# Second graph layer: VectorE's aggregate steps alternate with dot products of later tiles

## The chip, the cores and the metric

One Trainium2 (trn2) chip, one core of it. The metric is device time in microseconds of one execution. The profile is of one execution, taken by the hardware profiler; TensorE, VectorE, ScalarE, GpSimd and SyncE stand in it as PE, DVE, ACT, POOL and SP.

## What is computed

Two graph attention layers over 2048 nodes of width 512, each behind a layer norm with a ReLU and added to its input. The adjacency matrix is sparse (about two neighbours a node). The change touches the second layer alone:

```
q = h @ W_q.T + b_q;  k = h @ W_k.T + b_k;  v = h @ W_v.T + b_v
z = scale * (q @ k.T) * adj
z = where(z == 0, -10000, z)
out = relu(softmax(z, axis=1) @ v);   x = x + out
```

## The kernel before

The nodes are sorted by degree and lie in 16 tiles of 128 rows, `T` = 16. A tile has as many neighbour slots as its fullest row has neighbours (`SLOTS`): tiles 0 to 3 one, tile 4 none, 5 eight, 6, 8, 10, 12 and 14 two, 11, 13 and 15 three, 9 four, 7 five, 40 in all. A node without an edge, and every masked entry, gives all columns the same weight, so each output row is a base (the sum of all rows of h, times a factor of the tile, `e0`) plus a weighted sum of the rows of its neighbours.

Second layer, by engine, each in its own fixed order, with semaphores between them:

- **GpSimd** (`gather1`, L1293 to L1310) fetches the neighbours' rows of h from memory, one indirect DMA a slot, for the tiles in the order `SEQ1` (L82): 4, 0, 1, 2, 3, 6, 8, 10, 12, 14, 11, 13, 15, 9, 7, 5. Tile 5's eight come last. Each adds to the tile's semaphore `got[t]`. Behind them all it issues 16 scatters that add the results to the output (L1319).
- **VectorE** (L994 to L1091): `dot(t)` multiplies each fetched row with the tile's query and sums it, a score a slot (L1003). It waits once for all rows of the tile and for its query. `scores1(g)` and `normalise1(g)` do the softmax of a group of tiles; the groups (`PARTS`, L769) are 0 to 3; 6, 8, 10; 12, 14; 9, 11, 13, 15; 5, 7. `aggregate1(t)` adds weight times row to the base in place, an add a slot (L1044), each waiting for the add before it (`step`).
- **ScalarE** (L1188 to L1212) has a loop over k, the place in `SEQ1`: it copies the transposed tile for TensorE (L1199, `aT`), takes the exponentials of a group at the places of `EXP1_AT`, waits for a group's weights at those of `WEIGHTS_AT`, makes the bases listed in `BASES_AT` (L1173), and puts out the result of place k - 2 (L1180).
- **TensorE** (L1424 to L1464): `transposes1(k)` waits for the aggregate of place k; `products(k)` multiplies by W_v. The order is transposes of k, products of k - 1, transposes of k + 1, and so on.

Place numbers used below: 10 is tile 11, 11 is 13, 12 is 15, 13 is 9, 14 is 7, 15 is 5.

Of the kernel before, what the change touches and what calls it, by code (L numbers as in the profile page):

```python
# [6 lines left out]
ALU = mybir.AluOpType  # L7
# [23 lines left out]
TOP = 8  # L31
# [9 lines left out]
SLOTS = [sum(n > t for n in SLOT_TILES) for t in ORDER]  # L41
# [41 lines left out]
POS1 = {t: p for p, t in enumerate(SEQ1)}  # L83
ROW1 = {t: sum(SLOTS[i] for i in SEQ1[:p]) for p, t in enumerate(SEQ1)}
EXP1_AT = {2: 1, 4: 2, 8: 3, 11: 4}
BASES_AT = {0: (1, 2, 3), 1: (4,), 3: (5, 6, 7), 5: (8, 9), 9: (10, 11, 12), 10: (13,), 12: (14, 15)}
WEIGHTS_AT = {0: 1, 3: 2, 5: 3, 9: 4, 12: 5}
# [565 lines left out]
def sparse_layers(nc, v):  # L653
# [8 lines left out]
    with ctx:  # L662
# [3 lines left out]
        def sem(name):  # L666
            return ctx.enter_context(nc.semaphore("s_" + name))
# [89 lines left out]
        out_stored = sem("out_stored")  # L757
# [5 lines left out]
        hb = [h_t[:, 0, :], h_t[:, 1, :], spare[0], spare[1]]  # L763
# [37 lines left out]
        with block:  # L801
            @block.vector
            def _(dve):
# [192 lines left out]
                def dot(t):  # L996
                    dve.wait_ge(got[t], 32 * SLOTS[t])
                    dve.wait_ge(u_copied, U_NO[TURN[t]] + 1)
                    for s in range(SLOTS[t]):
                        dots[0] += 1  # L1000
                        if dots[0] > 2:
                            dve.wait_ge(dot_done, dots[0] - 2)
                        dve.tensor_tensor_reduce(junk[:, dots[0] % 2, :], u_all[:, t, 0:D], row(t, s), SCALE, 0.0,  # L1003
                                                 ALU.mult, ALU.add, z[:, t, s:s + 1]).then_inc(dot_done, 1)
# [33 lines left out]

                def aggregate1(t):
                    p = POS1[t]  # L1040
                    h = hb[p % 4]
                    dve.wait_ge(base_ready, p + 1)
                    for s in range(SLOTS[t]):
                        last = dve.scalar_tensor_tensor(h, row(t, s), z[:, t, s:s + 1], h, ALU.mult, ALU.add)  # L1044
                        if s < SLOTS[t] - 1:
                            step(last)
                        else:
                            last.then_inc(agg_ready, 1)
# [11 lines left out]
                for t in range(4):  # L1060
                    aggregate1(t)
                dot(8)
                dot(10)
# [4 lines left out]
                aggregate1(6)  # L1068
                dot(14)
                scores1(2)  # L1070
                aggregate1(8)
                normalise1(2)
                aggregate1(10)
                dot(11)
                dot(13)
                aggregate1(12)
                dot(15)
                dot(9)
                aggregate1(14)
# [3 lines left out]
                aggregate1(11)  # L1083
                dot(5)
                aggregate1(13)
                scores1(4)
                aggregate1(15)
                normalise1(4)
                aggregate1(9)
                aggregate1(7)  # L1090
                aggregate1(5)  # L1091

            @block.scalar
            def _(act):
# [100 lines left out]
                for k in range(T):  # L1195
                    act.wait_ge(a_tr, k + 1)
                    if k >= 2:
                        act.wait_ge(o_done, k - 1)
                    act.activation(aT[k % 2], bank[k % 2], ACT.Copy).then_inc(aT_done, 1)  # L1199
                    if k in EXP1_AT:  # L1200
                        exp_scores1(EXP1_AT[k])
                    if k in WEIGHTS_AT:
                        act.wait_ge(weights_ready, WEIGHTS_AT[k])
                    for p in BASES_AT.get(k, ()):
                        base_of(p)
                    if k == 0:
                        copy_u(15)
                    if k - 2 in BY_ACT:
                        output(k - 2)
# [589 lines left out]
```

## Time and profile before

| | us |
|---|---|
| median of 3 runs | 453.32 (452.29 to 454.43) |
| the profiled execution | 453.04 |
| its span, first to last instruction | 451.3 |

The page's first part gives busy time and share of the span by engine; the second cuts the span into 40 slices of 11.3 us, each digit the busy share in tenths (the clock that TensorE was granted in tenths of full speed). The second layer's part that the change touches fills about the last nine.

```profile
PE 392.1 (87%) x2070; PEld 279.3 (62%) x2070; DVE 369.5 (82%) x731; ACT 245.3 (54%) x511; POOL 256.9 (57%) x268
...
PE   6999999998699997999986997978998999968860
...
DVE  3999999986999999897799999689854568989900
ACT  5397777783999999772441442344433336243220
POOL 2335151321887856686786535883523777788740
PEclk9699999999999998999996999989999999989995
DMA  8999989710000023335655432763212667679951
```

### The profile page before, as it was taken

What the parts mean: (1) busy time and instruction counts of PE and PEld (TensorE: products, weight loads), DVE (VectorE), ACT (ScalarE), POOL (GpSimd) and SP (SyncE); (2) the same over time, 40 slices, a digit from 0 to 9 for tenths busy, and PEclk for the clock granted to TensorE, in tenths of its full rate; (3) what the DMA queues carried; (4) which work ended last, traced back from release to release, by engine and by line L of the source; (5) the groups of instructions that cost most, each with busy time, mean ns of one, the idle gap of its engine ahead of it and who ended that gap; (6) DMA issues with size and microseconds to landing.
All of it is one profiled execution on the core that took longest, in us unless ns stands there. A gap on an engine that the chain in (4) does not pass through costs nothing.

```text
span 451.3 us, 6256 instructions
## 1 busy us (share of the span) xinstructions
PE 392.1 (87%) x2070; PEld 279.3 (62%) x2070; DVE 369.5 (82%) x731; ACT 245.3 (54%) x511; POOL 256.9 (57%) x268
## 2 busy tenths in 40 slices
PE   6999999998699997999986997978998999968860
PEld 3887787786488886886553765645656855434430
DVE  3999999986999999897799999689854568989900
ACT  5397777783999999772441442344433336243220
POOL 2335151321887856686786535883523777788740
PEclk9699999999999998999996999989999999989995
DMA  8999989710000023335655432763212667679951
GB/s 316 388 376 352 327 301 357 267 54 25 4 6 6 8 46 82 87 105 156 223 161 152 155 96 82 204 198 129 94 47 93 190 205 199 202 172 131 119 70 19
DMA packets 26996, 70.02 MB, mean 155 GB/s; under 512 B 7892, under 2 KB 8148, under 8 KB 24788
## 3 DMA queue, kind: packets, MB, share of 16 engines
q0 software_dynamic: 13056, 38.45, 31.9%
q1 hardware_dynamic: 13904, 31.16, 19.1%
q8 instruction: 17, 0.28, 0.2%
q14 instruction: 15, 0.12, 0.1%
q10 hardware_dynamic: 4, 0.00, 0.0%
HBM read 52.47 MB, written 17.13 MB: 154 GB/s over the span
## 4 chain that ended last, share of the span: by engine, by line
POOL 29%; DVE 16%; issue 15%; PE 10%; DMA 1%; ACT 1%; DVEq 0%; POOLq 0%
POOL s_shared L1271 7%; PE psum L1349 6%; POOL s_shared L1300 5%; POOL out_dram L1284 4%; POOL s_shared L1252 3%; POOL s_rs L1282 3%; DVE s_shared L814 3%; DVE s_shared L812 3%; DVE s_shared L1044 3%; POOL s_x L1290 2%; POOL s_early L1300 2%; DVE s_shared L821 2%; PE psum L1450 2%; DVE s_x L828 2%; DVE h_t L1044 1%
## 5 line engine op out<-in xcount | busy, mean ns | idle before, releaser
L1101 ACT ACTIVATE s_shared<-psum,seq_all 128x320 bf16<-128x320 f32 x192 | 81.5, 567 | 7.2 <-PE psum L1349 5.2
L1349 PE MATMUL psum<-s_shared 128*128 128x198 bf16 x768 | 75.1, 254 | 10.5 <-POOL s_shared L1252 10.5
L1349 PEld LDWEIGHTS psum<-s_shared 128*128 128x128 bf16 x768 | 67.9, 98 | 18.3 <-POOL s_shared L1252 10.9
L563 PE MATMUL psum<-w_seq,hT 128*128 128x272 f32 x256 | 63.8, 404 | 0.4 <-ACT w_seq L424 0.4
L1371 PE MATMUL psum<-w_out,hT 128*128 128x512 f32 x128 | 61.6, 627 | 0.0
L563 PEld LDWEIGHTS psum<-w_seq,hT 128*128 128x128 f32 x256 | 49.3, 197 | 10.3 <-ACT w_seq L424 0.5
L1393 PE MATMUL psum<-w_qk,s_early 128*128 128x257 f32 x240 | 54.5, 379 | 0.0
L1393 PEld LDWEIGHTS psum<-w_qk,s_early 128*128 128x128 f32 x240 | 44.3, 189 | 6.0
L1271 POOL DMA_INDIRECT s_shared<-seq_dram,tab x30 | 37.5, 1249 | 11.3 <-issue 8.9
L1371 PEld LDWEIGHTS psum<-w_out,hT 128*128 128x128 f32 x128 | 26.3, 206 | 26.4 <-issue 25.5
L1252 POOL TENSOR_TENSOR s_shared<-s_shared 128x1056 f32<-128x1056 f32 x16 | 31.1, 1945 | 16.2 <-DVE s_shared L814 16.2
L282 POOL TENSOR_TENSOR rstd<-veps,power 128x1 f32<-128x1 f32 x16 | 8.9, 557 | 55.2 <-DVE veps L468 55.2
L480 DVE MAX8 near<-adj_ring 128x8 f32<-128x2048 f32 x16 | 36.6, 2285 | 0.6 <-DMA adj_ring<-in_adj_dram 0.6
L483 DVE FIND_INDEX8 tab<-near,adj_ring 128x8 uint32<-128x2048 f32 x16 | 36.6, 2285 | 0.0
L1282 POOL TENSOR_TENSOR s_rs<-s_ve,power 128x1 f32<-128x1 f32 x16 | 13.6, 849 | 39.1 <-DVE s_ve L916 39.0
L1319 POOL DMA_INDIRECT out_dram<-s_x,tab x16 | 28.0, 1747 | 10.8 <-ACT s_x L1180 7.2
L1152 ACT ACTIVATE h_t<-s_x,s_nm,s_rs 128x512 f32<-128x512 f32 x16 | 13.1, 816 | 35.9 <-DVE s_nm L923 35.9
L821 DVE TENSOR_SCALAR s_shared<-psum,neg_s 128x320 bf16<-128x320 f32 x64 | 30.7, 542 | 0.0
L380 ACT ACTIVATE squares<-adj_ring 128x2048 bf16<-128x2048 f32 x16 | 30.4, 1898 | 0.0
L1450 PE MATMUL psum<-wv_t,bout_bc 128*128 128x512 f32 x64 | 30.2, 617 | 0.0
L1300 POOL DMA_INDIRECT s_shared<-h_dram,s_near_rank x24 | 24.1, 1005 | 10.3 <-issue 7.0
L1450 PE MATMUL psum<-wv_t,hT 128*128 128x512 f32 x64 | 28.8, 592 | 0.0
(267 smaller groups left out, 741.8 us busy)
## 6 DMA issues: line engine op xcount, KB each, us to landing
adj_ring<-in_adj_dram SPq DMA_DIRECT2D x16, 1024.0 KB, 7.8
seq_dram<-seq_all POOLq DMA_DIRECT2D x16, 264.0 KB, 3.9
x_ring<-in_x_dram SPq DMA_DIRECT2D x16, 256.0 KB, 8.4
h_dram<-h_t SPq DMA_DIRECT2D x16, 256.0 KB, 2.3
w_seq<-in_L_gnn_W_seq_dram SPq DMA_DIRECT2D x1, 1024.0 KB, 5.7
w_q<-in_L_gnn_W_q_dram SPq DMA_DIRECT2D x1, 1024.0 KB, 13.4
w_k<-in_L_gnn_W_k_dram SPq DMA_DIRECT2D x1, 1024.0 KB, 16.9
w_v<-in_L_gnn_W_v_dram SPq DMA_DIRECT2D x1, 1024.0 KB, 10.9
```

The lines of the kernel that those rows point to most:

```text
L480: step(dve.max(near[:, t, :], adj_ring[:, t % AR, :]))
L483: dve.max_index(record[:, t, 0:TOP], near[:, t, :], adj_ring[:, t % AR, :]).then_inc(adj_searched, 1)
L563: last = pe.matmul(bank[2 + 2 * (t % 2) + i][:, 0:SX // 2], hT[:, t % 2, c * P:(c + 1) * P], w_seq[:, c, i * (SX // 2):(i + 1) * (SX // 2) ...
L821: last = dve.tensor_scalar(ind[i][:, j, PAD:], bank[6 + i][:, 0:LN], neg_s2[:, j - SIGNS, n:n + 1], 2.0, ALU.is_gt, ALU.mult)
L1101: last = act.activation(ind[i][:, j, PAD:], bank[4 + i][:, 0:LN], ACT.Sign, bias=seq_all[:, j, D + n:D + n + 1])
L1252: pool.tensor_tensor(split[i][:, :, 2, :], split[i][:, :, 1, :], top_half(split[i][:, :, 1, :]), ALU.subtract).then_inc(r2_done, 1)
L1271: pool.indirect_dma_start(G(t)[:, s, :], None, seq_dram[:, :], bass.IndirectOffsetOnAxis(tab[:, t, s:s + 1], 0)).then_inc(got[t], 16)
L1300: pool.indirect_dma_start(row(t, s), None, h1_dram[:, :], bass.IndirectOffsetOnAxis(near_rank[:, FIRST_SLOT[t] + s:FIRST_SLOT[t] + s + 1], ...
L1349: last = pe.matmul(acc(i)[:, k, 0:3 * W2], ind[i][:, j, k * P:(k + 1) * P], rhs.rearrange("p t w -> p (t w)"), start=(j == 0 and k != 1), ...
L1371: last = pe.matmul(bank[2 + k % 2], hidT[k % 2][:, c * P:(c + 1) * P], w_out[:, c, :], start=False, stop=(c == C - 1))
L1393: last = pe.matmul(bank[u_bank(t) + i][:, 0:hi - lo], h1T(t)[:, c * P:(c + 1) * P], w_qk[:, c, lo:hi], start=False, stop=(c == C - 1))
L1450: last = pe.matmul(bank[2 + t % 4], aT[t % 2][:, c * P:(c + 1) * P], wv_t[:, c, :], start=False, stop=(c == C - 1))
```

## The change

Two functions are new. `add_row(t, s)` is one step of an aggregate, with a semaphore of its own (`row_added`): a step waits for the step before it of the same tile, wherever that stands. `aggregate_and_dot(t, u, lo, hi)` issues a step of tile t and a dot product of tile u in turn. `dot` takes a range of slots. The order on VectorE becomes: adds of tiles 0 to 3 with dots of 8 and 10 in between, then 6 with 14, 8 with 11, 10 with 13, 12 with 15, 14 with 9, then 11, 13 and 15 each with some dots of tile 5, tile 9 alone between the last scores and their normalise step, and in the end a step of tile 7 and one of tile 5 in turn. On ScalarE the exponentials, waits for weights and bases move to other places of the loop.

```diff
--- before.py
+++ after.py
@@ -82,9 +82,9 @@
 SEQ1 = [4, 0, 1, 2, 3, 6, 8, 10, 12, 14, 11, 13, 15, 9, 7, 5]
 POS1 = {t: p for p, t in enumerate(SEQ1)}
 ROW1 = {t: sum(SLOTS[i] for i in SEQ1[:p]) for p, t in enumerate(SEQ1)}
-EXP1_AT = {2: 1, 4: 2, 8: 3, 11: 4}
-BASES_AT = {0: (1, 2, 3), 1: (4,), 3: (5, 6, 7), 5: (8, 9), 9: (10, 11, 12), 10: (13,), 12: (14, 15)}
-WEIGHTS_AT = {0: 1, 3: 2, 5: 3, 9: 4, 12: 5}
+EXP1_AT = {2: 1, 3: 2, 7: 3, 12: 4}
+BASES_AT = {0: (1, 2, 3, 4), 2: (5, 6), 3: (7,), 5: (8, 9), 8: (10, 11), 9: (12, 13), 13: (14, 15)}
+WEIGHTS_AT = {0: 1, 2: 2, 5: 3, 8: 4, 13: 5}
 STORED = T
 BY_ACT = [p for p in range(T) if TURN[SEQ1[p]] < STORED]
 BY_DVE = [p for p in range(T) if TURN[SEQ1[p]] >= STORED]
@@ -754,7 +754,7 @@
 
         z_ready, z_exp, agg_ready, a_tr, aT_done, o_done, o_added, o_relu, dot_done, base_ready, sums_ready, weights_ready, none_set = (
             sem(k) for k in "z_ready z_exp agg_ready a_tr aT_done o_done o_added o_relu dot_done base_ready sums_ready weights_ready none_set".split())
-        out_stored = sem("out_stored")
+        out_stored, row_added = sem("out_stored"), sem("row_added")
         z, zq, zp = (hT[:, 1, k * T * TOP:(k + 1) * T * TOP].rearrange("p (t s) -> p t s", t=T) for k in range(3))
         zc, zm, e0, den, z_t = (hT[:, 1, 3 * T * TOP + k * T:3 * T * TOP + (k + 1) * T] for k in range(5))
         none = sb("none", [P, 1], stack=lone_ctx)
@@ -993,10 +993,10 @@
 
                 dots = [0]
 
-                def dot(t):
+                def dot(t, lo=0, hi=TOP):
                     dve.wait_ge(got[t], 32 * SLOTS[t])
                     dve.wait_ge(u_copied, U_NO[TURN[t]] + 1)
-                    for s in range(SLOTS[t]):
+                    for s in range(lo, min(hi, SLOTS[t])):
                         dots[0] += 1
                         if dots[0] > 2:
                             dve.wait_ge(dot_done, dots[0] - 2)
@@ -1036,16 +1036,34 @@
                     step(dve.tensor_tensor(zz, zz, qq, ALU.subtract))
                     step(dve.tensor_tensor(zz, zz, bc(den, g), ALU.mult))
 
+                adds = [0]
+                last_add = {}
+
+                def add_row(t, s):
+                    h = hb[POS1[t] % 4]
+                    if s == 0:
+                        dve.wait_ge(base_ready, POS1[t] + 1)
+                    else:
+                        dve.wait_ge(row_added, last_add[t])
+                    ins = dve.scalar_tensor_tensor(h, row(t, s), z[:, t, s:s + 1], h, ALU.mult, ALU.add)
+                    if s == SLOTS[t] - 1:
+                        ins.then_inc(agg_ready, 1)
+                    else:
+                        adds[0] += 1
+                        last_add[t] = adds[0]
+                        ins.then_inc(row_added, 1)
+
                 def aggregate1(t):
-                    p = POS1[t]
-                    h = hb[p % 4]
-                    dve.wait_ge(base_ready, p + 1)
                     for s in range(SLOTS[t]):
-                        last = dve.scalar_tensor_tensor(h, row(t, s), z[:, t, s:s + 1], h, ALU.mult, ALU.add)
-                        if s < SLOTS[t] - 1:
-                            step(last)
-                        else:
-                            last.then_inc(agg_ready, 1)
+                        add_row(t, s)
+
+                def aggregate_and_dot(t, u, lo=0, hi=TOP):
+                    hi = min(hi, SLOTS[u])
+                    for i in range(max(SLOTS[t], hi - lo)):
+                        if i < SLOTS[t]:
+                            add_row(t, i)
+                        if lo + i < hi:
+                            dot(u, lo + i, lo + i + 1)
 
                 dve.memset(none[:, :], NONE).then_inc(none_set, 1)
                 step(dve.memset(z[:, :, :], 0.0))
@@ -1057,38 +1075,38 @@
                 scores1(0)
                 dot(6)
                 normalise1(0)
-                for t in range(4):
-                    aggregate1(t)
-                dot(8)
-                dot(10)
+                aggregate1(0)
+                dot(8, 0, 1)
+                aggregate1(1)
+                dot(8, 1, 2)
+                aggregate1(2)
+                dot(10, 0, 1)
+                aggregate1(3)
+                dot(10, 1, 2)
                 scores1(1)
                 constants(EARLY, T)
                 dot(12)
                 normalise1(1)
-                aggregate1(6)
-                dot(14)
+                aggregate_and_dot(6, 14)
                 scores1(2)
-                aggregate1(8)
+                aggregate_and_dot(8, 11)
                 normalise1(2)
-                aggregate1(10)
-                dot(11)
-                dot(13)
-                aggregate1(12)
-                dot(15)
-                dot(9)
-                aggregate1(14)
+                aggregate_and_dot(10, 13)
+                aggregate_and_dot(12, 15)
+                aggregate_and_dot(14, 9)
                 scores1(3)
                 dot(7)
                 normalise1(3)
-                aggregate1(11)
-                dot(5)
-                aggregate1(13)
+                aggregate_and_dot(11, 5, 0, 3)
+                aggregate_and_dot(13, 5, 3, 6)
+                aggregate_and_dot(15, 5, 6, 8)
                 scores1(4)
-                aggregate1(15)
+                aggregate1(9)
                 normalise1(4)
-                aggregate1(9)
-                aggregate1(7)
-                aggregate1(5)
+                for s in range(SLOTS[5]):
+                    if s < SLOTS[7]:
+                        add_row(7, s)
+                    add_row(5, s)
 
             @block.scalar
             def _(act):
@@ -1197,12 +1215,14 @@
                     if k >= 2:
                         act.wait_ge(o_done, k - 1)
                     act.activation(aT[k % 2], bank[k % 2], ACT.Copy).then_inc(aT_done, 1)
-                    if k in EXP1_AT:
+                    if k in EXP1_AT and k != 3:
                         exp_scores1(EXP1_AT[k])
                     if k in WEIGHTS_AT:
                         act.wait_ge(weights_ready, WEIGHTS_AT[k])
                     for p in BASES_AT.get(k, ()):
                         base_of(p)
+                    if k == 3:
+                        exp_scores1(EXP1_AT[k])
                     if k == 0:
                         copy_u(15)
                     if k - 2 in BY_ACT:
```

## Rows read from the trace of the kernel before

**Rows 1.** Chain of waits from 340 us: start, duration, what.
```profile
399.33 4.02 DMA s_shared<-h_dram,s_near_rank
...
437.53 1.55 POOL out_dram L1319
```

**Rows 2.** Timeline, GpSimd: start, duration, engine, line, operation, tiles, idle before.
```profile
348.31 0.98 POOL L1300 DMA_INDIRECT s_shared<-h_dram,s_near_rank  x1 [3.25 <-DMA h_dram<-h_t]
```

**Rows 3.** Timeline, VectorE, first aggregates of the second layer.
```profile
362.41 1.41 DVE L1044 SCALAR_TENSOR_TENSOR s_shared<-s_shared,hT 128x512 f32<-128x512 f32 x2
367.38 0.75 DVE L1044 SCALAR_TENSOR_TENSOR h_t<-s_shared,hT,h_t 128x512 f32<-128x512 f32 x1 [3.56 <-ACT h_t L1173]
368.05 0.74 DVE L1003 CUSTOM_DVE_ANT_0 w_seq<-seq_all,s_shared 128x512 f32<-128x512 f32 x1
```

**Rows 4.** Timeline, VectorE, from tile 11's aggregate to the last add.
```profile
400.55 2.34 DVE L1044 SCALAR_TENSOR_TENSOR s_shared<-s_shared,hT 128x512 f32<-128x512 f32 x3 [0.53 <-ACT s_shared L1173]
403.38 0.69 DVE L1003 CUSTOM_DVE_ANT_0 w_seq<-seq_all,s_early 128x512 f32<-128x512 f32 x1 [0.49 <-DMA s_shared<-h_dram,s_near_rank]
...
403.99 0.69 DVE L1003 CUSTOM_DVE_ANT_0 w_seq<-seq_all,s_early 128x512 f32<-128x512 f32 x1
...
410.52 0.17 DVE L1018 TENSOR_TENSOR hT<-hT 128x16 f32<-128x16 f32 x1
...
411.91 2.32 DVE L1044 SCALAR_TENSOR_TENSOR h_t<-w_out,hT,h_t 128x512 f32<-128x512 f32 x3
414.15 0.15 DVE L1030 TENSOR_TENSOR hT<-hT,s_others 128x2 f32<-128x2 f32 x1
...
415.38 0.75 DVE L1044 SCALAR_TENSOR_TENSOR h_t<-w_out,hT,h_t 128x512 f32<-128x512 f32 x1
...
425.37 3.12 DVE L1044 SCALAR_TENSOR_TENSOR s_shared<-s_shared,hT 128x512 f32<-128x512 f32 x4
```

**Rows 5.** Timeline, TensorE, the last tiles.
```profile
395.62 3.60 PE L1450 MATMUL psum<-wv_t,hT 128*128 128x512 f32 x8
402.94 0.74 PE L1434 MATMUL psum<-ident,s_shared 128*128 128x128 f32 x4 [3.73 <-DVE s_shared L1044]
...
403.90 5.04 PE L1450 MATMUL psum<-wv_t,bout_bc 128*128 128x512 f32 x8
410.66 0.66 PE L1434 MATMUL psum<-ident,s_shared 128*128 128x128 f32 x4 [1.72 <-DVE s_shared L1044]
...
414.80 0.60 PE L1434 MATMUL psum<-ident,h_t 128*128 128x128 f32 x4
...
428.54 0.66 PE L1434 MATMUL psum<-ident,s_shared 128*128 128x128 f32 x4 [1.32 <-DVE s_shared L1044]
...
432.90 3.60 PE L1450 MATMUL psum<-wv_t,bout_bc 128*128 128x512 f32 x8
```

**Rows 6.** Stretches: busy us of each engine, granted TensorE clock (PEclk), DMA.
```profile
core 0: us, PE busy (x) PEld busy (x) DVE busy (x) ACT busy (x) POOL busy (x), PEclk, DMA share, GB/s
...
235.30:239.70 4.40, 0.00 (x0) 0.00 (x0) 4.20 (x7) 0.65 (x2) 3.48 (x4) 0.98 0.45 127
240.40:246.50 6.10, 6.10 (x11) 3.17 (x12) 5.40 (x12) 1.41 (x2) 3.15 (x4) 0.51 0.30 107
...
298.10:300.90 2.80, 2.80 (x7) 1.81 (x8) 2.66 (x6) 0.60 (x1) 2.19 (x3) 0.50 0.66 181
362.00:399.00 37.00, 36.75 (x118) 18.46 (x116) 31.73 (x104) 14.61 (x32) 28.47 (x29) 1.00 0.69 202
...
403.50:406.70 3.20, 3.20 (x6) 1.56 (x5) 3.20 (x11) 1.69 (x3) 2.90 (x2) 0.50 0.91 132
```

**Rows 7.** Timeline, ScalarE, bases, copies and exponentials.
```profile
366.63 0.71 ACT L1173 ACTIVATE h_t<-w_seq,hT 128x512 f32<-128x512 f32 x1
...
395.66 0.23 ACT L1185 ACTIVATE hT<-hT 128x32 f32<-128x32 f32 x1 [3.55 <-DVE hT L1023]
...
415.44 0.60 ACT L1199 ACTIVATE hT<-psum 128x512 f32<-128x512 f32 x1 [2.53 <-PE psum L1434]
415.93 1.32 ACT L1173 ACTIVATE s_shared<-w_seq,hT 128x512 f32<-128x512 f32 x2
```

## The prediction

> **What bounds the kernel now.** I read the chain of waits first, for the end, then the timelines of the four engines over the second layer. In the chain, GpSimd's gathers of neighbour rows stand one behind the other from 348.31 us, 40 of them, to the last at 399.33, whose rows land 4.02 us later, at 403.35 [rows 1, 2]. Those rows are tile 5's, the last tile of `SEQ1`. Behind them VectorE takes over (dot products of tile 5, aggregates of 13, 15, 9, 7, 5), its last add ends at 428.5, and then TensorE runs: transposes at 428.54, products of tiles 7 and 5 until 436.51, the last scatter issued at 437.53, end 451.3 [rows 1, 4, 5]. The tail behind the products (14.8 us) holds nothing that the change touches, so I move it as one piece.
>
> Three engines matter up to 403. TensorE is full from 362 to 399 (36.75 of 37.00 us, [rows 6]): nothing that VectorE does sooner in that stretch can end the kernel sooner. From 399 on TensorE waits for VectorE: 3.73 us for tile 11, 1.72 for tile 13, 1.32 for tile 5 [rows 5]. So what decides is when, after 399, VectorE has tiles 11, 13, 15, 9, 7 and 5 ready, and how TensorE's own queue of seven tiles fits in between.
>
> **Prices.** A dot takes 0.61 us from its start to the next (403.38 to 403.99, [rows 4]). An add whose follower does not need it takes 0.67 (367.38 to the dot at 368.05, [rows 3]). An add whose follower does need it takes 0.78 (three in 2.32 to 2.34, [rows 4]). So each wait on the add just issued costs 0.11. A scores step takes 1.39 (410.52 to 411.91), a normalise step 1.23 (414.15 to 415.38) [rows 4]. TensorE takes 4.08 to 4.14 a tile at full clock (410.66 to 414.80, [rows 5]; two more tiles follow at 4.08 and 4.09), and 6.0 for the tile it began at 402.94 after the 3.73 us idle: its eight products took 5.04 instead of 3.60, at a granted clock of 0.50 (the 1.2 GHz level) from 403.5 to 406.7 [rows 5, 6].
>
> **Edit 1, the base of tile 3 made one step sooner** (`BASES_AT` 0 instead of 1), dots of 8 and 10 between the first adds. VectorE waited 3.56 us for that base at 363.8, because ScalarE made it only at 366.63, after a copy that waited for TensorE [rows 3, 7]. The wait goes. Dots of 8 and 10 move in front of it and read rows that land in the same few microseconds, so VectorE is some 3.6 us ahead afterwards. Worth to the end: nothing, by itself. TensorE covers it until 399 [rows 6], and the rows of tile 5 still land at 403.35, since no gather moves and GpSimd's waits stay as they are.
>
> **Edit 2, alternating adds and dots for tiles 6 to 14, and the moved exponentials and bases.** 1.28 a pair instead of 1.39: five tiles of two adds save 0.5 us; all before 399, hidden like edit 1. ScalarE now waits for scores and weights one step sooner (`EXP1_AT` 7, `WEIGHTS_AT` 8), with its copies for TensorE and its outputs queued behind. VectorE's scores of that group ended at 395.6 before; even without any lead the copy behind them would come near 396, 1 us late for products that begin at 395.62 [rows 5], and the 3.73 us idle behind them takes that. Cost nothing; without that cover 1 us.
>
> **Edit 3, tile 11 with the dots of tile 5.** This is the part that decides. Before, all three adds of tile 11 ran from 400.55 to 402.89 and only then did VectorE wait 0.49 us for tile 5's rows [rows 4]. Now the first add of 11 is followed by a dot of tile 5, which waits for all eight rows, until 403.35. The other two adds of 11 are queued behind it, and TensorE waits for them. VectorE's lead is worth nothing here: the wait ends at 403.35 whether it begins at 398 or at 401. From there: dot 403.38, add 403.99, dot 404.66, add 405.27, its end 0.77 later. Transposes of tile 11 start at 406.08, not at 402.94: 3.14 us later, after an idle of 7.0 us instead of 3.73.
>
> On VectorE it goes on at 0.61 and 0.67: the last add of 13 starts at 409.1, of 15 at 412.95, scores from 413.62 to 415.0, four chained adds of tile 9 to 418.0, normalise to 419.25. On TensorE: tile 11's place in the order brings the transposes of 11 and the products of 14, 6.0 at the low clock, to 412.08; then 4.08 each, and no wait, as 13 and 15 are ready at 409.9 and 413.7: transposes of 13 at 412.08, of 15 at 416.16, of 9 at 420.24.
>
> **Edit 4, the bases of 7 and 5 one step later, and their adds alternating.** Before, ScalarE made them behind its copy for tile 15 (415.44, base 415.93, [rows 7]). Now they stand behind its copy for tile 9, which waits for TensorE's transposes of 9. The copy starts 0.64 after the transposes (414.80 to 415.44) and the base 0.49 after that: 421.37. The add follows a base's start by 0.75 (366.63 to 367.38, [rows 3, 7]): 422.12. VectorE has nothing else from 419.25 on, a new wait of 2.9 us. Then ten adds alternate at 0.67 and three of tile 5 follow at 0.78: the fifth of tile 7 starts at 427.48 and TensorE gets it at 428.29 (0.81 after the start, as 427.73 to 428.54 before); tile 5 ends at 431.25. The alternation saves 0.11 on ten waits here, 1.1 us, and puts tile 7 behind nine adds instead of five.
>
> TensorE's order is transposes of 7, products of 9, transposes of 5, products of 7, products of 5. It is free at 424.32, waits 3.97 us for tile 7, and then the products of tile 9 stand between the two transposes. Before, the products of 9 ran beside tile 5's eight adds; now only three adds of tile 5 are left beside them. So: 428.29 + 4.08 = 432.37 for the transposes of tile 5, then 7.97 as before (428.54 to 436.51): 440.34, **3.83 us later** than now.
>
> To this comes the clock after the 3.97 us idle. Between 170 us and the tail the trace of before has five idles of TensorE of 2 us and more (one is the 3.73 us one); each is followed by the low clock for 2.8 to 6.2 us of work, as from 240.4 to 246.5 behind the longest of them, over 4.4 us, and from 298.1 to 300.9 [rows 6]; after the idles of 1.72 and 1.32 it stayed at full. Half of 2.8 to 3.4 us is given up: 1.4 to 1.7. I take 1.5; the ends are 0 and 1.9 (the measured 6.0 against 4.08).
>
> **Sum**, against the profiled execution: 451.3 + 3.83 + 1.5 = 456.6 of span. Its own time is 453.04, 1.74 above its span and 0.28 below the median of 453.32. Forecast 453.04 + 5.3 = **458.4**. Ends: without the second fall of the clock 456.9; without the first either, the transposes of 9 come at 418.3, the base waits for normalise instead and everything is 1.9 sooner, 455.0; with the first lasting as after that longest idle (3.1 lost instead of 1.9) and 1.9 for the second, 460.0.
>
> **Rivals.** (a) Not slower: TensorE's own work is the end, with no wait left in it. What remains from the transposes of 11 took 402.94 to 436.51 less waits of 1.72 and about 1.4, 30.4 us; from 406.08 that ends at 436.5, and the time is 453.0, as now. It decides if tile 7 is there when TensorE is free, 424.32, which needs its base 4 us before 422.12. For it: TensorE has been the full engine until 399, and edit 1 gives VectorE 3.6 us. Against: that lead ends in the wait for tile 5's rows, and normalise alone ends at 419.25, 1 us too late. Chance 0.08, with the warm-clock case of 455.0 beside it 0.07.
>
> (b) Alternating saves nothing: if an add keeps 0.78 whatever follows, tile 11 comes 0.2 later and tile 7 0.9 later, 459.5. Against it: the 0.67 in [rows 3], though those are a few steps with other neighbours. Chance 0.12. The Trainium skill, "VectorE: DVE Perf Modes", section "The DRAIN you can't avoid", holds that a wait behind each operation costs nothing beyond what the pipeline's emptying costs anyway, so that there would be nothing to save; the trace speaks against that rule with 0.78 and 0.67.
>
> (c) Slower still: the dots' repeated waits (rows, the tile's query, the dot before last) are felt, or the clock stays low through both idles, 460 and above. The first dot of a tile carries the same waits and starts 0.67 behind its add [rows 3], so I hold them for hidden. Chance 0.06.
>
> (d) Faster: rows of tile 5 land sooner, or the adds of 11 do not stand behind them. No gather moves, so only chance would do it. 0.04.
>
> **Chances.** The forecast, 456.9 to 459.3, has 0.63, the rest as above. Half a per cent is 2.3 us, about what a measurement of this kernel can tell from no change. Slower by more than that (above 455.6): 0.63 + 0.12 + 0.06 + the upper part of the case at 455.0, 0.03, together 0.84. Within it 0.08 + 0.04 = 0.12, faster 0.04. For 8 in 10 the range reaches from the warm-clock case to the case of two long falls: 455.0 to 460.2.
>
> **What would show it.** In the timeline after: one add of tile 11 before 403.3 and two after, VectorE idle some 5 us in between; transposes of tile 11 near 406.1; the copy for tile 9 near 420.9, the base of tile 7 right behind it; VectorE idle near 419 to 422; TensorE idle near 424 to 428, a low clock after it; the last products ending 440 to 442. I am wrong if TensorE meets no idle after 406, if VectorE's wait for tile 5 does not come with tile 11 unfinished, or if the base of tile 7 is there when normalise ends.

## The result, and the profile after

| | us |
|---|---|
| before, median of 10 runs | 453.21 (452.29 to 454.51) |
| after, median of 9 runs | 458.75 (458.2 to 461.89) |
| ratio | 1.0128, 95% interval 1.0107 to 1.015 |
| the profiled execution after, its span | 456.29, 454.5 |

The change makes the kernel 1.3% slower; the forecast was 458.4. The profiled execution is 1.9 us shorter than the shortest of the nine timed ones (458.2), so something that lengthens those may be missing from its trace; a second profile below bears on that. Below are the lines of the changed kernel that answer to those of before. First the page's slices, 40 of 11.4 us: TensorE's slice 36 (398 to 409 us) has a 3 where there was a 6, and slice 38 a 6 where there was an 8.

```profile
PE   7999999998799998999969997888989999939660
```

VectorE's timeline (start, duration, engine, line, operation, tiles, idle before), with [rows 4] beside it: one add of tile 11 at 397.42, then 5.05 us of waiting for tile 5's rows, then tile 11's other two adds, with a dot between them. The rows are there at 403.2, as before, though their last gather was issued 1.25 us sooner (398.08 against 399.33): it took 5.13 us to land instead of 4.02. Normalise begins at 417.58, and at 421.58 the first add of tile 7 has waited 2.77 us for its base. The eight adds from 422.25 take 5.38, 0.67 each.

```profile
398.08 5.13 DMA s_shared<-h_dram,s_near_rank
```

```profile
397.42 0.75 DVE L1048 SCALAR_TENSOR_TENSOR s_shared<-s_shared,hT 128x512 f32<-128x512 f32 x1 [0.53 <-ACT s_shared L1191]
403.23 0.69 DVE L1003 CUSTOM_DVE_ANT_0 w_seq<-seq_all,s_early 128x512 f32<-128x512 f32 x1 [5.05 <-DMA s_shared<-h_dram,s_near_rank]
...
403.85 0.75 DVE L1048 SCALAR_TENSOR_TENSOR s_shared<-s_shared,hT 128x512 f32<-128x512 f32 x1
404.51 0.68 DVE L1003 CUSTOM_DVE_ANT_0 w_seq<-seq_all,s_early 128x512 f32<-128x512 f32 x1
...
405.12 0.75 DVE L1048 SCALAR_TENSOR_TENSOR s_shared<-s_shared,hT 128x512 f32<-128x512 f32 x1
...
417.58 0.15 DVE L1030 TENSOR_TENSOR hT<-hT,s_others 128x2 f32<-128x2 f32 x1
...
421.58 0.75 DVE L1048 SCALAR_TENSOR_TENSOR s_shared<-bv_bc,hT,s_shared 128x512 f32<-128x512 f32 x1 [2.77 <-ACT s_shared L1191]
422.25 5.38 DVE L1048 SCALAR_TENSOR_TENSOR s_shared<-s_early,hT,s_shared 128x512 f32<-128x512 f32 x8
```

TensorE's timeline, with [rows 5]. A tile's turn is from the start of its transposes to the start of the next tile's. TensorE waits 7.91 us for tile 11 (3.73 before), runs through the tiles after it without a wait, waits 3.81 us for tile 7, and then has tiles 9, 7 and 5 to multiply. The last products end at 439.74 (436.50 before), 14.8 us before the end, as before.

```profile
394.42 3.60 PE L1470 MATMUL psum<-wv_t,hT 128*128 128x512 f32 x8
405.93 1.11 PE L1454 MATMUL psum<-ident,s_shared 128*128 128x128 f32 x4 [7.91 <-DVE s_shared L1048]
...
407.26 4.37 PE L1470 MATMUL psum<-wv_t,bout_bc 128*128 128x512 f32 x8
411.47 0.60 PE L1454 MATMUL psum<-ident,s_shared 128*128 128x128 f32 x4
...
419.64 0.60 PE L1454 MATMUL psum<-ident,h_t 128*128 128x128 f32 x4
...
427.69 0.66 PE L1454 MATMUL psum<-ident,s_shared 128*128 128x128 f32 x4 [3.81 <-DVE s_shared L1048]
...
431.84 0.60 PE L1454 MATMUL psum<-ident,s_shared 128*128 128x128 f32 x4
...
436.14 3.60 PE L1470 MATMUL psum<-wv_t,bout_bc 128*128 128x512 f32 x8
```

ScalarE's timeline, with [rows 7]: the base of tile 3 now starts at 361.63 (366.63 before), and the base of tile 7 stands right behind the copy for tile 9.

```profile
361.63 0.71 ACT L1191 ACTIVATE h_t<-w_seq,hT 128x512 f32<-128x512 f32 x1
...
420.27 0.60 ACT L1217 ACTIVATE bout_bc<-psum 128x512 f32<-128x512 f32 x1 [2.71 <-PE psum L1454]
420.77 1.32 ACT L1191 ACTIVATE s_shared<-w_seq,hT 128x512 f32<-128x512 f32 x2
```

Stretches of the same execution (busy us of each engine, granted clock, DMA), with [rows 6]: 0.50 behind the first wait, full behind the second.

```profile
core 0: us, PE busy (x) PEld busy (x) DVE busy (x) ACT busy (x) POOL busy (x), PEclk, DMA share, GB/s
...
406.00:408.40 2.40, 2.40 (x7) 1.73 (x8) 2.40 (x7) 1.08 (x2) 2.10 (x2) 0.50 0.97 116
...
423.90:427.60 3.70, 0.00 (x0) 0.00 (x0) 3.70 (x7) 0.00 (x0) 0.53 (x1) 1.00 0.54 71
427.80:431.80 4.00, 4.00 (x13) 2.04 (x14) 2.76 (x4) 1.08 (x2) 1.56 (x1) 1.00 0.00 0
```

### The profile page after: what moved, and what is told of

It reads as the page before. It is cut to its first block, busy times and chain, and to the rows that moved or that the text cites. A ratio compares the mean times of both kernels' runs of the same rounds, so it can differ in the third digit from the quotient of the medians.

```text
span 454.5 us, 6275 instructions
## 1 busy us (share of the span) xinstructions
PE 393.4 (87%) x2070; PEld 281.5 (62%) x2070; DVE 366.6 (81%) x731; ACT 245.6 (54%) x511; POOL 254.6 (56%) x268
## 3 DMA queue, kind: packets, MB, share of 16 engines
q0 software_dynamic: 13056, 38.45, 31.6%
## 4 chain that ended last, share of the span: by engine, by line
POOL 28%; PE 16%; issue 15%; DVE 10%; DMA 2%; ACT 1%; DVEq 0%; POOLq 0%; ACTq 0%
PE psum L1369 8%; POOL s_shared L1291 7%; POOL s_shared L1320 5%; PE psum L1470 5%; POOL out_dram L1304 4%; POOL s_shared L1272 3%; POOL s_rs L1302 3%; DVE s_shared L814 3%; DVE s_shared L812 2%; POOL s_x L1310 2%; POOL s_early L1320 2%; DVE s_shared L1048 2%; DVE s_x L828 1%; DMA s_shared<-h_dram,s_near_rank 1%; POOL w_out L1320 1%
## 5 line engine op out<-in xcount | busy, mean ns | idle before, releaser
L1291 POOL DMA_INDIRECT s_shared<-seq_dram,tab x30 | 37.3, 1243 | 11.3 <-issue 8.8
L1339 POOL DMA_INDIRECT out_dram<-s_x,tab x16 | 25.6, 1598 | 17.7 <-ACT s_x L1198 14.4
L1470 PE MATMUL psum<-wv_t,bout_bc 128*128 128x512 f32 x64 | 29.5, 605 | 0.0
```

The costliest lines, as they stand in the source:

```text
L1291: pool.indirect_dma_start(G(t)[:, s, :], None, seq_dram[:, :], bass.IndirectOffsetOnAxis(tab[:, t, s:s + 1], 0)).then_inc(got[t], 16)
L1470: last = pe.matmul(bank[2 + t % 4], aT[t % 2][:, c * P:(c + 1) * P], wv_t[:, c, :], start=False, stop=(c == C - 1))
```

## The experiments

A yardstick for them all: from the start of tile 5's first dot, when its rows have landed, to the end of the last products. It leaves out the first layer, whose length varies (the gathers of the second started between 346.6 and 349.1 us in the profiles), the landing of the rows, which varies too (54.7 to 56.1 us behind the first gather where VectorE waits for them), and what comes behind the products. With the best order VectorE does not wait for these rows, so there they may have landed a little before the yardstick starts. The first fall is that of the granted clock in TensorE's wait for tile 11, the second that in its wait for tile 7. It is 33.1 us before (403.38 to 436.50) and 36.5 after (403.23 to 439.74).

| run | median us | ratio to before, 95% interval | rows to products' end | behind it |
|---|---|---|---|---|
| changed kernel | 458.75 | 1.0128, 1.0107 to 1.015 | 36.5 | 14.8 |
| the same again | 459.37 | 1.0163, 1.0132 to 1.0193 | 39.3 | 14.7 |
| adds of 11 and 13 first | 452.59 | 0.9975, 0.9953 to 0.9998 | 33.1 | 14.9 |
| bases at place 12 | 454.75 | 1.0033, 1.0015 to 1.0051 | 34.6 | 15.0 |
| plain tail | 458.29 | 1.0092, 1.0067 to 1.0116 | 37.3 | 15.1 |
| idle matmuls, 44 short | 457.51 | 1.01, 1.0077 to 1.0122 | 35.1 | 18.4 |
| idle matmuls, 10 long | 458.1 | 1.0105, 1.0078 to 1.0131 | 35.1 | 18.6 |
| 10 long behind the products | 462.88 | 1.0204, 1.0173 to 1.0236 | 39.7 | 18.2 |
| front part only | 454.16 | 1.0012, 0.9984 to 1.004 | 34.1 | 15.0 |
| first base only | 455.17 | 1.0031, 0.9995 to 1.0067 | 33.0 | 14.9 |
| best order | 451.3 | 0.9956, 0.993 to 0.9983 | 31.6 | 15.1 |
| best order, idle matmuls | 453.2 | 1.0007, 0.9993 to 1.0022 | 29.5 | 18.6 |
| best order, plain tail | 449.79 | 0.9938, 0.9913 to 0.9963 | 30.0 | 14.8 |

**Adds of 11 and 13 first.** Which of the two late steps makes it slow, tile 11's adds behind the wait or the later bases? (`dot(5, 0, 6)` holds the six dots that stood between those adds.)

```diff
-                aggregate_and_dot(11, 5, 0, 3)
-                aggregate_and_dot(13, 5, 3, 6)
+                aggregate1(11)
+                aggregate1(13)
+                dot(5, 0, 6)
```

> The changed kernel with all adds of tiles 11 and 13 ahead of the first dot of tile 5. Theory (the adds of 11 behind the wait for tile 5's rows decide): tile 11 ready near 399.8 in the changed kernel's profile instead of 405.9, TensorE idle about 2 us there instead of 7.9; tile 7's base, still behind the copy for tile 9, comes 5.2 us sooner, and the products end 5.2 us sooner. From the profiled 456.29 that is 451.1, up to 452.6 where the clock falls in TensorE's wait for tile 7; the median 450.5 to 453, at least 5 below the changed kernel's 458.75. Rival (the moved bases of 7 and 5 alone make it slow): no more than 1.5 us gained, 457 or above.

TensorE's timeline: the wait for tile 11 is 1.51 us and ends at 399.53.

```profile
399.53 0.66 PE L1455 MATMUL psum<-ident,s_shared 128*128 128x128 f32 x4 [1.51 <-DVE s_shared L1048]
...
422.27 1.00 PE L1455 MATMUL psum<-ident,s_shared 128*128 128x128 f32 x4 [3.85 <-DVE s_shared L1048]
...
423.49 4.77 PE L1471 MATMUL psum<-wv_t,bout_bc 128*128 128x512 f32 x8
428.10 0.60 PE L1455 MATMUL psum<-ident,s_shared 128*128 128x128 f32 x4
```

It is 6 us faster than the changed kernel and about as fast as the one before (0.9975, by an interval that ends at 0.9998). The products end at 436.00, 3.7 us sooner than in the changed kernel's profile, not 5.2, because here the clock fell in the wait of 3.85 us for tile 7: that turn took 5.83 us (422.27 to 428.10), 1.7 more than the 4.15 in the changed kernel. Less that, 5.4 us are won, close to the 5.2 expected. The adds behind the wait are the larger part of the loss.

**Bases at place 12.** The other late step alone.

```diff
-BASES_AT = {..., 9: (12, 13), 13: (14, 15)}
-WEIGHTS_AT = {0: 1, 2: 2, 5: 3, 8: 4, 13: 5}
+BASES_AT = {..., 9: (12, 13), 12: (14, 15)}
+WEIGHTS_AT = {0: 1, 2: 2, 5: 3, 8: 4, 12: 5}
```

> The changed kernel with the bases of 7 and 5 made at place 12, as in the kernel before. Theory (that wait is a term of its own): the base of tile 7 starts at 418.6 instead of 420.77, VectorE's wait of 2.8 us shrinks to about 0.5, TensorE's wait for tile 7 falls from 3.8 to about 1.6 us, and the end comes 2.2 us sooner; where the clock fell in that wait, another 1.5 us. Profile near 454, median 454.5 to 456.5. Rival (tile 11 alone makes it slow): unchanged within 1 us, 457.8 to 459.7.

VectorE's and then TensorE's timeline:

```profile
419.29 0.75 DVE L1048 SCALAR_TENSOR_TENSOR s_shared<-bv_bc,hT,s_shared 128x512 f32<-128x512 f32 x1 [0.56 <-ACT s_shared L1191]
```

```profile
425.39 0.66 PE L1454 MATMUL psum<-ident,s_shared 128*128 128x128 f32 x4 [1.11 <-DVE s_shared L1048]
```

VectorE waits 0.56 us for the base instead of 2.77, TensorE 1.11 for tile 7 instead of 3.81, and the clock stays up. The median falls by 4.0 us to 454.75. So both steps count. The two experiments together take away more than the change cost (6.2 and 4.0 us against 5.5); both shorten or move the same wait for tile 7, and its low clock, which is the likely reason.

**TensorE kept busy.** What does the low clock cost? Here matmuls into a bank that nobody reads fill most of TensorE's two waits, ahead of the transposes of tiles 11 and 7.

```diff
                     else:
+                        for _ in range({10: 30, 14: 14}.get(k, 0)):
+                            pe.matmul(bank[7], ones_b[:, :], bias_rows[:, 0, 0:D])
                         transposes1(k)
```

> The changed kernel with idle matmuls into an unused bank ahead of the transposes of tile 11 (30 of them, about 6.6 us) and of tile 7 (14, about 3.1 us). Theory (the clock falls in both of TensorE's waits, and in the profiled execution only in the first): granted clock 1.00 through both, the first tile behind 405.9 takes 4.1 instead of 5.5 us; profile 1.4 us sooner, about 454.9, and the median, which holds executions with a second fall, 2.9 to 3.6 sooner, 455.2 to 455.9. Rival (the distance of 2.5 us between the median and the profiled execution has nothing to do with the clock): 457 to 457.5.

```profile
404.27 0.66 PE L1454 MATMUL psum<-ident,s_shared 128*128 128x128 f32 x4 [0.32 <-DVE s_shared L1048]
...
408.41 0.60 PE L1454 MATMUL psum<-ident,s_shared 128*128 128x128 f32 x4
```

The clock stayed at 1.00, and the turn of tile 11 took 4.14 us (404.27 to 408.41) where it took 5.54: the products end 35.1 us after the rows instead of 36.5, the 1.4 that was expected. But the end came 18.4 us behind the products instead of 14.8, and the profile (456.65) and the median (457.51) lie where the rival had them; with a longer end they do not tell the two apart. A second form has fewer, longer idle matmuls:

```diff
+                        for _ in range({10: 7, 14: 3}.get(k, 0)):
+                            pe.matmul(bank[7], ones[:, 0:P], w_qk[:, 0, 0:D])
```

> The changed kernel with TensorE kept busy in its two waits as in the run with 44 idle matmuls, but by 10 idle matmuls of full precision, which are longer: 7 ahead of tile 11 (about 6 us), 3 ahead of tile 7 (2.6 us). That run ended its products 35.1 us after the rows landed, against 36.5 in the changed kernel, and yet spent 18.4 us instead of 14.8 behind them. Theory (the extra time at the end hangs on the number of added instructions, not on a busy TensorE): products end 35.1 us after the rows land, within 0.4, and 14.8 us behind them; median 1.4 to 3 us below 458.75, 455.5 to 457.4. Rival (the end is longer whenever TensorE was busy through the waits): again about 18 us behind the products, 457.3 or above.

35.1 again, and 18.6 behind: the theory, that fewer instructions would shorten the end, missed, and the rival's 458.1 came. Next, the same 10 behind the last products:

```diff
                 products(T - 1)
+                for _ in range(10):
+                    pe.matmul(bank[7], ones[:, 0:P], w_qk[:, 0, 0:D])
```

> The changed kernel with the 10 idle matmuls of full precision behind the last products, where nothing waits for them but the end, 14.8 us later. Theory (added instructions make the end longer, as the program's code takes more to load: 18 packets in a queue of instruction loads in both runs with idle matmuls against 15 or 16): again 18 to 18.6 us behind the products, median near 462. Rival (the end was longer because TensorE was busy through the two waits): 14.8 us and the changed kernel's 458.75 within 1.

18.2 us behind, and a median 4.1 us above the changed kernel's, though nothing kept TensorE busy in its waits: the clock fell in both, and the turns of tiles 11 and 7 took 6.04 and 6.85 us. So busy waits are not needed for it. The idle matmuls do not hold the end themselves either: they ran until 452.2, and the span ended at 461.8. What is common to all four runs with idle matmuls is in the page's list of queues (packets, MB, share): 18 packets in both queues of instruction loads. First the changed kernel, then the best order with 3 idle matmuls.

```profile
q8 instruction: 17, 0.28, 0.3%
q14 instruction: 16, 0.12, 0.1%
```

```profile
q8 instruction: 18, 0.29, 0.3%
q14 instruction: 18, 0.15, 0.1%
```

The times of these loads say more. In the ten profiles without idle matmuls the last of them, a group of four, sets in 15.3 to 15.6 us behind the products, 0.6 us past the end of the span (in the changed kernel's, none from 440 to 454 us and four from 454 to 458). In the four with idle matmuls a group of four sets in at the same distance, 15.3 to 15.5 us, but the span then goes on for 2.9 to 3.1 us, and one more load of 16 KB follows past its end (with 10 matmuls behind the products, four from 446 to 461 us and one from 461 to 466). So the end there lies behind one more round of instruction loads, with 3 added matmuls as with 44. That the last instructions wait for these loads is inferred from the times; why so few added instructions bring it is not shown.

**The same kernel again.** Is the first profile typical of the changed kernel?

> The changed kernel once more, for a second profile of it. Its first profile took 456.29 and its timed median is 458.75. Theory (the clock falls in TensorE's wait for tile 7 in some executions and not in others, as it fell after 3.85 us in the run with the adds of 11 and 13 first and stayed up after 3.81 us in the first profile; and the first fall costs between 1.4 and 2.2): another profile near 458 to 459 shows a low clock behind the wait for tile 7, or a first fall over 1.9, the rows of tile 5 to the end of the products 37 to 38.7 us. Rival (the distance comes from the first layer alone): 36.5 us again within 0.4, with the gathers starting later than 347.1 by what the time is longer.

TensorE's timeline, and the stretch behind the second wait:

```profile
404.64 1.11 PE L1454 MATMUL psum<-ident,s_shared 128*128 128x128 f32 x4 [6.62 <-DVE s_shared L1048]
...
410.40 0.60 PE L1454 MATMUL psum<-ident,s_shared 128*128 128x128 f32 x4
...
426.63 1.12 PE L1454 MATMUL psum<-ident,s_shared 128*128 128x128 f32 x4 [3.80 <-DVE s_shared L1048]
...
427.96 5.54 PE L1470 MATMUL psum<-wv_t,bout_bc 128*128 128x512 f32 x8
433.34 0.60 PE L1454 MATMUL psum<-ident,s_shared 128*128 128x128 f32 x4
```

```profile
core 0: us, PE busy (x) PEld busy (x) DVE busy (x) ACT busy (x) POOL busy (x), PEclk, DMA share, GB/s
...
426.70:431.40 4.70, 4.70 (x10) 2.49 (x11) 2.79 (x4) 1.08 (x2) 1.88 (x1) 0.50 0.00 0
```

The wait for tile 7 is 3.80 us, as in the first profile (3.81), but here the clock fell in it and stayed at 0.50 until past 431: the turn of tile 7 took 6.71 us (426.63 to 433.34) against 4.15 (427.69 to 431.84). That is 2.56 of the 2.8 us between the two (39.3 and 36.5). With the first fall the turn of tile 11 took 5.76 us here, 5.54 there. At 39.3 the yardstick is over the 37 to 38.7 that were expected. The gathers started at 347.12 in both, so the first layer has no part in it; the rows were there 1.3 us sooner here (401.94), so the execution is only 1.45 us longer (457.74). The run with 10 matmuls behind the products has the changed kernel's order up to there, and its turn of tile 7 took 6.85 us after a wait of 3.81. So of three profiles of this order two have the second fall, and the first one has not.

**Plain tail.** Tiles 7 and 5 one behind the other.

```diff
-                for s in range(SLOTS[5]):
-                    if s < SLOTS[7]:
-                        add_row(7, s)
-                    add_row(5, s)
+                aggregate1(7)
+                aggregate1(5)
```

> The changed kernel with the last two tiles one behind the other, 7 then 5. Theory (TensorE is short of tile 7, not of tile 5): tile 7 ready at 425.5 instead of 427.7, TensorE's wait 1.6 instead of 3.8 us and no fall of the clock in it; tile 5 ready at 431.6 as TensorE comes for it at 431.8 in the changed kernel; the products end as in the profiled execution, so a profile near 456.2 and a median 1 to 2 us below 458.75, 456.5 to 457.8. Rival (the alternation's 1.1 us on VectorE are on the path): 1 us slower, 459.8.

TensorE waited 1.66 us for tile 7 and 1.87 for tile 5, with no fall of the clock, and the yardstick is 37.3; the turn with the first fall took 6.31 here, 0.8 more than in the first profile, and without that it is 36.5, the same as there without a second fall. The alternation at the end wins nothing in these two profiles. The median is 0.46 below 458.75, less than the 1 us expected, and with medians that spread by 1 us I call that inconclusive.

**Front part only, first base only.** What is the lead of VectorE worth? The first is the changed kernel with the old order from tile 11 on, and the old places for it:

```diff
-EXP1_AT = {2: 1, 3: 2, 7: 3, 12: 4}
+EXP1_AT = {2: 1, 3: 2, 7: 3, 11: 4}
-BASES_AT = {..., 13: (14, 15)}
+BASES_AT = {..., 12: (14, 15)}
-WEIGHTS_AT = {..., 13: 5}
+WEIGHTS_AT = {..., 12: 5}
...
-                aggregate_and_dot(11, 5, 0, 3)
...
+                aggregate1(11)
+                dot(5)
+                aggregate1(13)
+                scores1(4)
+                aggregate1(15)
+                normalise1(4)
+                aggregate1(9)
+                aggregate1(7)
+                aggregate1(5)
```

The second is the kernel before with this:

```diff
-BASES_AT = {0: (1, 2, 3), 1: (4,), 3: (5, 6, 7), ...}
+BASES_AT = {0: (1, 2, 3, 4), 3: (5, 6, 7), ...}
```

> The changed kernel's order up to the weights of the fourth group (the earlier base of tile 3, the alternating adds and dots, the earlier exponentials and bases), and from tile 11's adds on the order and places of the kernel before. Theory (the front part is worth nothing to the end): tile 11 is ready about 3 us sooner than before, TensorE waits longer for tile 13 instead, the clock falls there, and the products end as long after tile 5's rows land as before (33.2 us in its profile), within 0.7. Median 452.5 to 454. Rival (VectorE's lead of 3.6 us carries to the end, and the tail order alone loses it): 449.5 to 451.

> The kernel before with one edit: the base of tile 3 at place 0 instead of 1. Theory: VectorE's wait of 3.56 us near 364 goes, and the end does not move: rows of tile 5 to the end of the products 33.2 us within 0.7, median 452.5 to 454. Rival (lead kept): 3 us faster, 449.5 to 451.

TensorE's timeline of the first:

```profile
400.34 0.66 PE L1453 MATMUL psum<-ident,s_shared 128*128 128x128 f32 x4 [1.40 <-DVE s_shared L1048]
...
410.46 1.11 PE L1453 MATMUL psum<-ident,s_shared 128*128 128x128 f32 x4 [5.82 <-DVE s_shared L1048]
...
411.80 5.46 PE L1469 MATMUL psum<-wv_t,hT 128*128 128x512 f32 x8
```

Tile 11 is there at 400.34, 2.8 us ahead of tile 5's rows (0.4 before), and TensorE then waits 5.82 us for tile 13, whose adds still stand behind tile 5's dots, and behind that wait the clock is low (5.46 us for eight products instead of 3.60). That turn took 6.63 us, 0.8 more than the turn with the low clock before (402.94 to 408.77, where the next transposes would have begun), and the yardstick of 34.1 is 0.2 over what was expected. Both medians lie a little above the kernel before, by intervals that take in no change, and above what was expected; the second, 455.17, by 1.2 us, though its profile (33.0) is not. By itself the lead is worth nothing that these runs show.

**Best order.** If adds that are ready go ahead of the wait, all of them should: 11, 13 and two of 15, then the first five dots of tile 5, each with an add of 15 or 9 behind it, and the other three.

```diff
-                aggregate_and_dot(11, 5, 0, 3)
-                aggregate_and_dot(13, 5, 3, 6)
-                aggregate_and_dot(15, 5, 6, 8)
-                scores1(4)
-                aggregate1(9)
-                normalise1(4)
+                aggregate1(11)
+                aggregate1(13)
+                add_row(15, 0)
+                add_row(15, 1)
+                for s in range(SLOTS[5]):
+                    dot(5, s, s + 1)
+                    if s == 0:
+                        add_row(15, 2)
+                    elif s <= SLOTS[9]:
+                        add_row(9, s - 1)
+                scores1(4)
+                normalise1(4)
```

The tail of this form, of a second one, and the addition of a third to the first:

```diff
+                for t, s in ((7, 0), (7, 1), (7, 2), (5, 0), (7, 3), (5, 1), (7, 4), (5, 2), (5, 3), (5, 4), (5, 5), (5, 6), (5, 7)):
+                    add_row(t, s)
...
+                for t in (7, 5):
+                    aggregate1(t)
...
+                        for _ in range({14: 3}.get(k, 0)):
+                            pe.matmul(bank[7], ones[:, 0:P], w_qk[:, 0, 0:D])
```

> The changed kernel with all adds of 11 and 13 and two of 15 ahead of tile 5's dots, the dots alternating with the last add of 15 and those of 9, and in the tail three adds of tile 7 ahead of the alternation. Theory (tile 11 and then tile 7 decide): TensorE waits under 2 us for tile 11 and not for 13, 15 and 9; tile 7's base starts at about 414.2 in the changed kernel's time frame, tile 7 is ready at 420, tile 5 at 424.4, and the products end 29.4 us after the rows land, against 33.2 before; with the clock's fall in a wait of 3.8 us for tile 7 up to 31. Median 449.5 to 451, 2 to 4 us below the kernel before. Rival (the landing of tile 5's rows and the dots behind it set the end whatever the order): 452.5 to 454.

> The best order so far (11, 13 and most of 15 ahead of tile 5's dots, those alternating with 15 and 9) with the last two tiles one behind the other, 7 then 5. Theory: tile 7 is ready near 418.7 in that run's frame instead of 419.8, so a fall of the clock in TensorE's wait for it is hidden behind tile 5, ready at 424.8; the products end 29.9 us after the rows, against 31.6 there. Median 449.3 to 450.8. Rival (the second wait, for tile 5, lets the clock fall instead, or the chained adds cost what is won): 451.3 or above.

> The best order so far with 3 idle matmuls of full precision (2.6 us) in TensorE's wait of 3.9 us for tile 7. Theory: no fall of the clock there, tile 7's turn takes 4.2 instead of 6.8 us, the products end 29.6 us after the rows instead of 31.6, and if the end stays at 15 us behind them the median is 449 to 450. Rival (even these few instructions lengthen the end): 18 us behind the products and 452.5 or above.

TensorE's timeline of the form with the plain tail:

```profile
399.67 0.66 PE L1458 MATMUL psum<-ident,s_shared 128*128 128x128 f32 x4 [1.61 <-DVE s_shared L1048]
...
419.05 1.11 PE L1458 MATMUL psum<-ident,s_shared 128*128 128x128 f32 x4 [2.82 <-DVE s_shared L1048]
...
425.22 0.66 PE L1458 MATMUL psum<-ident,s_shared 128*128 128x128 f32 x4 [0.45 <-DVE s_shared L1048]
```

It waits 1.61 us for tile 11, not for 13, 15 and 9, 2.82 for tile 7, with a fall of the clock (that turn took 6.17 us) that costs nothing, as TensorE still waits 0.45 us for tile 5 behind it. At 449.79 it beats the kernel before by 0.6% (0.9938, 0.9913 to 0.9963) and the changed one by 9 us. The first form waits 3.88 us for tile 7, and the turn took 6.76 us: its 31.6 and 451.3 lie a shade above what was expected (31 and 451). The idle matmuls brought the yardstick to 29.5, as forecast, and gave it all back behind the products, as the rival had it.

## Why the prediction was right, and where it was not

- **The adds of 11 behind tile 5's rows** (edit 3): forecast, transposes of 11 at 406.08; the profile has 405.93, and VectorE's wait of some 5 us is 5.05. Putting the adds first removed it, and the median came down to that of before. That the moment fits to 0.15 us is chance: the gathers started 1.2 us sooner than before and the last rows took 1.1 us longer to land. For the same reason TensorE's idle was 7.91, not 7.0.
- **The base of 7 behind the copy for 9** (edit 4): forecast copy 420.88, base 421.37, add 422.12, wait 2.9; measured 420.27, 420.77, 421.58, 2.77. Tile 7 was forecast at 428.29 and came at 427.69, TensorE's wait 3.97 against 3.81. These are 0.5 to 0.6 sooner because the turn of tile 11 took 5.54, not the 6.0 taken over from before. Of these 0.46, 0.17 is a slip of the sum: 6.0 runs to the end of the products, while the 4.08 beside it runs to the next transposes, which start 0.17 before the products end (414.80 against 414.97).
- **3.83 us later for the products' end**, before the second fall of the clock: 3.24 in the first profile (439.74 against 436.50), the 0.46 of that turn and 0.15 of the landing less.
- **The price of the second fall was mis-sized**, and so was its bound. I took 1.5, from 0 to 1.9, from idles of the trace of before that were each followed by the low clock. After waits of 3.80 to 3.88 us for tile 7 the turn behind cost 0, 2.56 and 2.70 us more than 4.15 in three profiles of the changed kernel's order, 1.7 with the adds first and 2.6 with the best order. The Trainium skill, "TensorE: Matmul & The Clock Gate", section "Part 1: The HAM clock gate (the "warmup" mystery)", says that the windows in which the chip watches TensorE run freely and are not tied to the kernel's start; by that rule two executions with one and the same wait can differ, and the two profiles, 0 and 2.56, agree with it. Both ends could be read in the trace of before. The 6.1 us of low clock behind the longest idle [rows 6] give 3.1 us, and I used them for the first fall alone. And my count of idles began at 170 us: one of 2.95 us at 118 was left out. The 36 matmuls behind it ran at a granted clock of 1.00 and took 3.38 us there; in the profile after, behind the same idle, the clock was 0.60 until 120.5 and they took 4.94 (before, then after):

```profile
118.32 3.38 PE L1349 MATMUL psum<-s_shared 128*128 128x198 bf16 x36 [2.95 <-POOL s_shared L1252]
```

```profile
118.16 4.94 PE L1369 MATMUL psum<-s_shared 128*128 128x198 bf16 x36 [2.95 <-POOL s_shared L1272]
```

- **That the median came within 0.4 us of 458.4 is in part luck.** Against the profiled execution, from which the sum starts, the change measured 3.25 us (456.29 against 453.04), not 5.3. Where the second fall came, two misses work against each other: 3.24 instead of 3.83 in front of it, and 2.6 to 2.7 instead of 1.5 for it. The range of 455.0 to 460.2 held the median, not the slowest run.
- **Alternating saves 0.11 an add** (against rival b): with a dot or another tile's add in between an add takes 0.66 to 0.67 (403.85 to 404.51; 5.38 for eight), 0.78 where it is chained. The rule of the Trainium skill that the forecast weighed ("VectorE: DVE Perf Modes", section "The DRAIN you can't avoid"), by which there would be nothing to save, does not agree with these adds. The saving is real and does not reach the end: with the plain tail the products end as soon.
- **Edits 1 and 2 worth nothing**: two runs show no gain, within their intervals. TensorE's wait moves from tile 11 to tile 13.
- **Rival a, TensorE's own work as the end**: it needed tile 7 there when TensorE was free, at 423.9; it came 3.81 us later.

What stays open is how often the second fall comes. Timed executions leave no trace, but each has its span and its mean granted clock on record. Ten others on record for the changed kernel have spans of 456.3 to 460.0 us against 454.5 in the first profile, and eight of them a mean clock of 0.940 to 0.944 against 0.950, which is about what some 5 us more at half the clock would make of it. That fits a second fall in most of them; the mean does not say where the clock was low, and the kernel before has 0.944 to 0.958. Open too is why a few idle matmuls bring one more round of instruction loads at the end.

## What to carry to other kernels

An instruction that waits for the last data to arrive holds back everything behind it on its engine, so put in front of it whatever is ready and wanted by another engine; interleave only behind that point. Before counting on a saving inside an engine, look at which tile the next engine waits for, and at what the order of that engine puts between this tile and the end. And where a change lets TensorE stand idle as long as here, price the clock with both outcomes.

## What was not expected

- The same wait of 3.8 us let the clock fall in two executions and not in a third, and the low clock then added 2.56 and 2.70 us to a turn of 4.15.
- With 3 to 44 idle matmuls added, the end came 18.2 to 18.6 us behind the last products instead of 14.7 to 15.1, in each of four runs, behind one more round of instruction loads.
